# Attention with three PSUM tiles for transposes in turn, and VectorE's eviction put ahead of its bias and maximum

### What is the reference?

```python
sim = jnp.einsum('bhid,bjd->bhij', q, k) + bias      # bias is (16, 1024, 1025), one head for each
sim = jnp.where(causal, neg, sim)
attn = jax.nn.softmax(sim, axis=-1)
out = jnp.einsum('bhij,bjd->bhid', attn, v)
out = out.transpose(0, 2, 1, 3).reshape(b, n, HEADS * DIM_HEAD)
return layernorm(out @ Wo, g_out)
```

### What was edited?

The tiles `t` become three, `r` is gone, and pieces take the three tiles in turn, whichever engine evicts them; transposes wait for the piece three before. Evictions are still dealt alternately to ScalarE and VectorE. The transposes of reciprocals (128 to 16 columns) go into the last 128 columns of the tile of job 3's or 19's piece, and the engine that evicts the piece copies them too; that is VectorE as before. In VectorE's iteration m, the pieces of job m now come ahead of the bias and maximum of job m+2.

```diff
+FIRST = ((3, 0), (3, 1), (0, 0), (0, 1))
+RDEN_AT = (3, 19)
...
-    RING, PT_RING = 4, 8
+    RING, PT_RING, SLOTS = 4, 8, 3
...
-        r_ps = core.ps("r", [P, BANK])
-        t_ps = [core.ps(f"t{i}", [P, BANK]) for i in range(2)]
+        t_ps = [core.ps(f"t{i}", [P, BANK]) for i in range(SLOTS)]
...
+        def slot_of(g):
+
+            return g % SLOTS if g >= 0 else (NE + g) % SLOTS
+
+        def slot_emptied(eng, c, g):
+
+            before = g - SLOTS
+            if before < 0:
+                before = max(x for x in range(NE - PRE, NE) if slot_of(x) == slot_of(g)) - NE
+            eng.wait_ge(moved[event(0, before) % 2], emptied(c, before))
...
-            def turn(c, g, m, first, blocks):
-                pe.wait_ge(moved[event(0, g) % 2], emptied(c, g - 2))
+            def turn(c, g, m, first, blocks, at_first):
+                slot_emptied(pe, c, g)
                 for u in range(blocks):
-                    last = nc.tensor.transpose(t_ps[event(0, g) % 2][:, u * P:(u + 1) * P],
+                    last = nc.tensor.transpose(t_ps[slot_of(g)][:, u * P:(u + 1) * P],
                                                sim[m % RING][:, (first + u) * P:(first + u + 1) * P], ident[:, :])
+                if m in RDEN_AT and not (at_first and m < 16):
+                    f = int(m < 16)
+                    last = turn_reciprocals(slot_of(g), c - f, f)
                 last.then_inc(t_ready, 1)
...
-                            pe.wait_ge(moved[event(0, g) % 2], emptied(c, g - 2))
-                            turn_queries(event(0, g) % 2, x, y)
+                            slot_emptied(pe, c, g)
+                            turn_queries(slot_of(g), x, y)
...
+        def move_reciprocals(eng, copy, from_ps, c, f, first=False):
+
+            if not first:
+                eng.wait_ge(rden_out, 16 * (2 * c + f - 1))
+            copy(rden_t[f][:, :], from_ps[0:NQ, 3 * P:4 * P]).then_inc(rden_moved, 1)
...
             def body(c, items, first, last):
                 for m in range(JOBS):
+                    move_pieces(dve, copy, c, items, m, 1, first)
                     if m + 2 < JOBS:
                         add_bias(c, m + 2, items)
                     elif not last:
                         add_bias(c + 1, m + 2 - JOBS)
                     if m % 16 == 14:
                         null_scores(c, m // 16)
-                    move_pieces(dve, copy, c, items, m, 1)
                     if m == 16:
                         reciprocals(c, 0, first)
-                    if m == 19:
-                        move_reciprocals(c, 0, first)
                     if m == 0 and not first:
                         reciprocals(c - 1, 1)
-                    if m == 3 and not first:
-                        move_reciprocals(c - 1, 1, False)
```

More of the change, by code:

```diff
@@ L631, in attend_phase @@
             core.sem(n) for n in ("null_ready", "p0_ready", "den_step", "pool_did", "consts", "ns_ready"))
-        rden_ready, rden_turned, rden_moved, rden_out, rows_in, scaled = (
-            core.sem(n) for n in ("rden_ready", "rden_turned", "rden_moved", "rden_out", "rows_in", "scaled"))
+        rden_ready, rden_moved, rden_out, rows_in, scaled = (
+            core.sem(n) for n in ("rden_ready", "rden_moved", "rden_out", "rows_in", "scaled"))
         bias_in = [core.sem(f"bias_in{f}") for f in range(2)]
@@ L935, in turn_queries, with turn_reciprocals @@
                 last.then_inc(t_ready, 1)
[L937 to L942, removed]
+            def turn_reciprocals(slot, c, f):
+                pe.wait_ge(rden_ready, 2 * c + f + 1)
+                return nc.tensor.transpose(t_ps[slot][0:NQ, 3 * P:4 * P], rden[f][:, :], ident[:, :])
             def weigh(c, step, items):
@@ L963, in _ @@
             pe.wait_ge(split_ready, 1)
[L964 to L968, removed]
+            for k, (p, head) in enumerate(FIRST):
+                if k >= SLOTS:
+                    pe.wait_ge(moved[(k - SLOTS) % 2], NE // 2 + (k - SLOTS) // 2 + 1)
+                turn_queries(slot_of(k - PRE), p, head)
             score(0, 0)
@@ L982, in body @@
                         if kind == "probs":
[L983 to L987, removed]
+                            turn(c, g, m, x, y, first)
                     if m % 4 == 0:
@@ L996, in body @@
                                 pe.wait_ge(split_ready, split_done(c + (m >= 16), int(m < 16)))
-                            pe.wait_ge(moved[event(0, g) % 2], emptied(c, g - 2))
-                            turn_queries(event(0, g) % 2, x, y)
+                            slot_emptied(pe, c, g)
+                            turn_queries(slot_of(g), x, y)
             pairs_loop(pe, body)
             weigh(PAIRS - 1, STEPS - 1, last_plan)
-            turn_reciprocals(PAIRS - 1, 1)
+            slot_emptied(pe, PAIRS - 1, len(last_plan))
+            turn_reciprocals(slot_of(len(last_plan)), PAIRS - 1, 1).then_inc(t_ready, 1)
         def slot_free(eng, c, k):
@@ L1007, in slot_free, with move_pieces @@
             eng.wait_ge(pv_done, weighed(c, step) if k >= PT_RING else weighed(c - 1, step))
-        def move_pieces(eng, copy, c, items, m, mine):
+        def move_reciprocals(eng, copy, from_ps, c, f, first=False):
+            if not first:
+                eng.wait_ge(rden_out, 16 * (2 * c + f - 1))
+            copy(rden_t[f][:, :], from_ps[0:NQ, 3 * P:4 * P]).then_inc(rden_moved, 1)
+        def move_pieces(eng, copy, c, items, m, mine, first):
             for g, kind, k, x, y in events_of(items, m):
                 if event(0, g) % 2 == mine:
+                    from_ps = t_ps[slot_of(g)]
                     if kind == "probs":
@@ L1015, in move_pieces @@
                         eng.wait_ge(t_ready, turned(c, g))
-                        copy(pt[k % PT_RING][:, 0:y * P], t_ps[mine][:, 0:y * P]).then_inc(moved[mine], 1)
+                        if m in RDEN_AT and not (first and m < 16):
+                            f = int(m < 16)
+                            move_reciprocals(eng, copy, from_ps, c - f, f, first)
+                        copy(pt[k % PT_RING][:, 0:y * P], from_ps[:, 0:y * P]).then_inc(moved[mine], 1)
                     else:
                         eng.wait_ge(t_ready, turned(c, g))
-                        copy(qa[y][:, x * BANK:(x + 1) * BANK], t_ps[mine][:, :]).then_inc(moved[mine], 1)
+                        copy(qa[y][:, x * BANK:(x + 1) * BANK], from_ps[:, :]).then_inc(moved[mine], 1)
         def move_first_queries(eng, copy, mine):
             eng.sem_inc(moved[mine], NE // 2)
-            for k, p in enumerate((3, 0)):
-                eng.wait_ge(t_ready, NE + 2 * k + mine + 1)
-                copy(qa[mine][:, p * BANK:(p + 1) * BANK], t_ps[mine][:, :]).then_inc(moved[mine], 1)
+            for k, (p, head) in enumerate(FIRST):
+                if k % 2 == mine:
+                    eng.wait_ge(t_ready, NE + k + 1)
+                    copy(qa[head][:, p * BANK:(p + 1) * BANK], t_ps[slot_of(k - PRE)][:, :]).then_inc(moved[mine], 1)
         @block.scalar
@@ L1061, in body @@
                         null_exps(c, m // 16)
-                    move_pieces(act, copy, c, items, m, 0)
+                    move_pieces(act, copy, c, items, m, 0, first)
                     if m % 16 == 14:
@@ L1109, in reciprocals @@
                 if not first:
-                    dve.wait_ge(rden_turned, r - 1)
+                    dve.wait_ge(rden_moved, r - 1)
                 dve.wait_ge(den_step, r + 1)
                 nc.vector.reciprocal(rden[f][:, :], half(den, f)).then_inc(rden_ready, 1)
[L1114 to L1119, removed]
             move_first_queries(dve, copy, 1)
@@ L1132, in body @@
                         null_scores(c, m // 16)
-                    move_pieces(dve, copy, c, items, m, 1)
                     if m == 16:
                         reciprocals(c, 0, first)
-                    if m == 19:
-                        move_reciprocals(c, 0, first)
                     if m == 0 and not first:
                         reciprocals(c - 1, 1)
-                    if m == 3 and not first:
-                        move_reciprocals(c - 1, 1, False)
             pairs_loop(dve, body)
             reciprocals(PAIRS - 1, 1)
-            move_reciprocals(PAIRS - 1, 1)
+            dve.wait_ge(t_ready, turned(PAIRS - 1, len(last_plan)))
+            move_reciprocals(dve, copy, t_ps[slot_of(len(last_plan))], PAIRS - 1, 1)
 def output_phase(nc, keep, big, l):
```

### Where does the old version spend its time?

The page is one execution under the profiler, slowest core; times in us unless marked ns, Lnnn a source line. Parts: engine busy times, 40 slices in busy tenths (PEclk is TensorE's granted clock), DMA queues, the critical chain, the costliest instruction groups (busy, mean ns, idle before and its releaser), DMA issues. The chain is left out here.

```text
span 2083.3 us, 36322 instructions
## 1 busy us (share of the span) xinstructions
PE 1611.5 (77%) x12252; PEld 1331.7 (64%) x12252; DVE 1224.0 (59%) x2737; ACT 877.5 (42%) x1911; POOL 461.1 (22%) x458
## 2 busy tenths in 40 slices
PE   1377688888888859399968648888888886939988
PEld 0134577777777748377754347777777775737776
DVE  5633466666666634577774526666666664347776
ACT  1121466666666630222214226666666664012222
POOL 1000433333333210100000163434244320110000
PEclk9688799999999989699988769999999999969998
DMA  2097232223233300300000001111111111020000
GB/s 82 7 101 95 84 89 89 83 84 88 79 90 91 98 22 0 101 1 1 1 1 0 6 30 47 42 46 35 50 51 39 47 36 43 2 76 1 11 11 21
DMA packets 53161, 97.95 MB, mean 47 GB/s; under 512 B 5826, under 2 KB 32082, under 8 KB 53076
## 3 DMA queue, kind: packets, MB, share of 16 engines
q1 hardware_dynamic: 53076, 96.84, 17.9%
HBM read 85.03 MB, written 11.80 MB: 46 GB/s over the span
## 5 line engine op out<-in xcount | busy, mean ns | idle before, releaser
L1097 DVE CUSTOM_DVE_ANT_0 attend_sim<-attend_s,attend_bias,attend_ns 128x384 f32<-128x384 f32 (+7 forms) x384 | 313.0, 815 | 286.2 <-PE attend_s L918 231.5
L925 PE MATMUL attend_t<-keep_ident,attend_sim 128*128 128x128 f32 x2304 | 340.9, 275 | 127.3 <-DVE attend_pt L1075 126.0
L1034 ACT ACTIVATE attend_sim<-attend_sim,attend_nmax 128x1024 f32<-128x1024 f32 (+7 forms) x512 | 395.5, 774 | 69.6 <-DVE attend_nmax L1097 63.9
L925 PEld LDWEIGHTS attend_t<-keep_ident,attend_sim 128*128 128x128 f32 x2304 | 271.3, 141 | 187.1 <-issue 159.8
L1029 ACT ACTIVATE attend_pt<-attend_t 128x512 f32<-128x512 f32 (+3 forms) x384 | 188.7, 491 | 293.2 <-PE attend_t L925 292.8
L918 PE MATMUL attend_s<-layer_ka,attend_qa 128*128 128x512 f32 (+2 forms) x768 | 273.5, 410 | 14.4 <-POOL attend_qb L836 11.9
L958 PE MATMUL attend_o<-attend_pt,layer_v 128*64 128x128 f32 x4608 | 279.8, 275 | 1.9 <-DVE attend_pt L1075 1.9
L958 PEld LDWEIGHTS attend_o<-attend_pt,layer_v 128*64 128x64 f32 x4608 | 249.0, 137 | 23.5 <-issue 23.5
L1075 DVE COPY attend_pt<-attend_t 128x512 f32<-128x512 f32 (+3 forms) x384 | 212.8, 554 | 27.1 <-PE attend_t L925 22.3
L918 PE MATMUL attend_s<-layer_kb,attend_qb 128*128 128x512 f32 (+2 forms) x768 | 228.0, 351 | 0.0
L1097 DVE CUSTOM_DVE_ANT_0 attend_sim<-attend_s,keep_square,attend_ns 128x1024 f32<-128x1024 f32 (+3 forms) x128 | 104.3, 815 | 100.7 <-PE attend_s L918 77.5
(11 more groups left out here) (205 smaller groups left out, 2507.2 us busy)
## 6 DMA issues: line engine op xcount, KB each, us to landing
attend_rows<-scratch SPq DMA_DIRECT2D x32, 512.0 KB
bias_table<-early_table SPq DMA_DIRECT2D x1, 9216.0 KB, 95.6
attend_bias<-in_fside_16xSxS SPq DMA_DIRECT2D x8, 1024.0 KB, 6.5
keep_square<-bias_table SPq DMA_DIRECT2D x8, 1024.0 KB, 5.1
attend_bias<-in_fside_16xSxS SPq DMA_DIRECT2D x8, 896.0 KB, 4.8
attend_bias<-in_fside_16xSxS SPq DMA_DIRECT2D x8, 768.0 KB, 6.1
attend_bias<-bias_table SPq DMA_DIRECT2D x8, 768.0 KB, 4.3
attend_bias<-in_fside_16xSxS SPq DMA_DIRECT2D x8, 640.0 KB, 4.2
```

The costliest lines, as they stand in the source:

```text
L925: last = nc.tensor.transpose(t_ps[event(0, g) % 2][:, u * P:(u + 1) * P], sim[m % RING][:, (first + u) * P:(first + u + 1) * P], ident[:, :])
L1034: nc.scalar.activation(sim[m % RING][:, 0:width], sim[m % RING][:, 0:width], ACT.Exp, bias=nmax[:, t:t + 1], scale=-1.0, accum_out=rsum[:, ...
L1097: nc.vector.tensor_tensor_reduce(sim[m % RING][:, 0:width], s_ps[short][:, 0:width], tile, -1.0, ns0[:, t:t + 1], ALU.add, ALU.min, nmax[: ...
```

### What were the times without the change?

| what | before |
|---|---|
| median of 3 executions | 2081.03 us (2080.59 to 2084.66) |
| profiled execution, its own time | 2085.13 us |
| profiled execution, span | 2083.3 us |
| mean granted TensorE clock | 0.925 |
| PE busy | 1611.5 us, 77% |
| DVE busy | 1224.0 us, 59% |
| ACT busy | 877.5 us, 42% |
| POOL busy | 461.1 us, 22% |

### What was predicted before the run?

The prediction took TensorE to set the pace in the attention loops. From 2081 us it added 51 for the later bias and took off 13 for the third tile, about 2119, shaded to 2115 us; 8 times in 10 between 2090 and 2136.

### What happened to the run time?

About level: a run takes 0.44% more time than it did.

The changed kernel takes 2091.99 us (median of 8 executions, 2090.2 to 2096.53), the kernel before in the same comparison 2084.02 us (8 executions, 2080.59 to 2087.05). The ratio is 1.0044, with a 95% interval of 1.0031 to 1.0057: slower by 8 us, and the interval leaves 6 to 12 us. The profiled execution took 2090.2 us, its span is 2088.4 us and its mean granted clock 0.927, against 2083.3 us and 0.925 before. The predicted 2115 us was too high.

A forecast was written before the change was run, and what follows sets the result against it.

The forecast's parts named there:

- TensorE's wait for the eviction: Attention loops, ahead of job 3's transposes: 126.0 us in 128 quads, about 1.0 us each; the change removes it.
- the long scores would win nothing: Quad shown: eviction, bias and hand-overs from 567.5 give 569.6; the next long scores began at 569.36 before.
- The price of the later bias: Job 4's transposes start 0.6 us later in the quad shown, on average 0.4, times 128 quads: 51 us.
- the quad read: The one quad priced in rows: job 4's transposes were to start at about 571.0 instead of 570.39.
- The chain: VectorE's eviction 0.69, bias 1.28, hand-overs 0.05 to 0.1, then ScalarE's exponential 1.15 and accumulator read 0.20, before job 4's transposes.
- the average over widths: Delay of job 4's transposes with narrower tiles, estimated at 0.5 down to 0.1 us, on average 0.4.
- The gain of the third tile: Between the two query transposes: the third tile alone saves the 0.21 us wait, 64 times, 13 us.
- The sum: Whole kernel: 2081 + 51 - 13, about 2119 us, taken as 2115 because hand-overs may be shorter than estimated.
- The start: The time of the kernel before, from which the prediction summed: 2081 us.
- The direction: Whole kernel: slower by over 0.2%, chance 0.82; within 0.2% 0.04, faster by over 0.2% 0.14.
- The strongest way to the other side: Bias hides behind short scores and transposes; a quarter of 126 us won net, about 2050 us; no chance of its own.

### Why was the prediction right in direction and wrong in size?

**The main cause.** The changed kernel is 8 us slower because a gain of 75 us and a loss of 82 us nearly cancel. The gain is the third tile: with three tiles and VectorE's old order (the bias of a job ahead of the copy of the job two before it) the kernel took 2009.5 us, 75 us less than before (2084.35), as TensorE no longer waits for VectorE's copy ahead of its transposes. The loss is the new order: with the copy put ahead of the bias everywhere, as in the change, the kernel took 2092.0 us, as the bias now waits for the transposes and for the copy, and TensorE waits for the bias. This loss sits at one job in four: with the copy ahead everywhere except after the third job of each four, the kernel took 2002.9 us; with the copy ahead only there, 2085.2 us (one execution). There the bias starts 1.24 us after the third job's transposes begin instead of 0.35 us. Of these 0.9 us, 0.6 are the copy, and 0.3 are time in which VectorE waits for the transposes that it is to copy.

**The step that TensorE's wait for the eviction goes, and that the bias, now behind the eviction, holds TensorE.** Right. The wait of 126.0 us ahead of the transposes went to nearly nothing, and a wait of 112.4 us for the bias came ahead of the scores. The prediction said that the long scores would win nothing; in the quad of 1024-key jobs that it read they ran 2.58 us after the third job's transposes began, against 2.51 before.

**The price of the later bias: the transposes of the next four's first job start 0.6 us later in the quad read, 0.4 us on average, times 128 quads, 51 us.** This is the step that failed. The mechanism was right, the size double: in that quad it is 0.32 us (3.86 against 3.54 us from the third job's transposes to those of the job two behind it), and over all it is 0.22 us a quad. In 124 quads of the two layers, the stretches from the transposes of a quad's third job to the next values' matmuls grew by 27 us in all. Two errors are in it. The chain was too long: the prediction summed a copy of 0.69, a bias of 1.28 and hand-overs to 2.1 us, and took 1.4 us from there to the transposes, an exponential of 1.15, its accumulator read of 0.20 and a hand-over. The trace of the changed kernel has 1.95 us from the start of the copy to the start of the scores, and 1.28 us from there to the transposes. The bias starts 0.08 us before the copy's recorded end, and the accumulator read 0.10 us before the exponential's, where the prediction had put them end to end. And the average over widths was a guess. By the width of the next four's first job, the median loss in this stretch is 0.38 us (1024 keys), 0.39 and 0.35 (896), 0.27 and 0.25 (768), 0.13 and 0.04 (640), and -0.01 for the quad that ends a pair. There the next four's first job is again of 1024 keys, but this stretch, up to its transposes, took 4.00 us already before, more than the 3.54 in the quad read. The prediction had priced one quad in rows, one with nearly the largest loss.

**The gain of the third tile: the wait between two sets of transposes of queries, 0.21 us, 64 times, 13 us.** Also mis-sized: the stretches from the values' matmuls to the transposes of the third job, which hold the transposes of queries, shrank by 22 us. Where the short job has one block, the stretch went from 4.42 to 4.10 us, where it has three, from 4.79 to 4.31. In this second case ScalarE's copy, which the second four transposes waited for, takes 0.49 us instead of 0.28, and the wait was 0.42 us instead of 0.21. The prediction had read the row of the narrow case. Nor did it see that the new order alone would lengthen this wait: with two tiles and the new order the kernel took 2140 us, 56 more than before, 12 of them in this stretch. Taken part by part, the third tile on top of the new order is therefore worth 48 us and not 13, and on top of the old order 75.

**The sum.** 2081 + 51 - 13 gave 2119, shaded to 2115. With the measured terms, + 27 - 22, it is 5 us above the kernel before, as in the two profiled executions; the medians are 8 us apart. The start was 3 us low as well: the kernel before took 2084 us in the comparison. Both errors pushed the same way, and the time lies just inside the range of 2090 to 2136 us by its median. The direction, held at 0.82, was in part luck: two terms of over 20 us differ by 5 us with the forecast sign, and the prediction was off by 24 us in one and by 9 us in the other.

**The strongest way to the other side**, 2050 us if the bias hides behind the short scores and transposes, did not come with the copy ahead of the bias. It is what happens when the copy stays behind: from the third job's transposes to those of the job two behind it, quads of 640-key jobs then take 2.25 us, and 3.14 with the changed order. The prediction never priced the third tile with the old order, where the whole gain was.

The Trainium skill, Perfetto Trace Analysis, section Optimizing Tensor Performance (Matmuls), advises that independent groups of matmuls rotate through different PSUM banks, so that the evacuation of one overlaps the next group's matmuls. The runs agree: two tiles made three gave 75 us with VectorE's old order, and 48 us with the new one.

### What carries over to other kernels?

A further buffer and an earlier eviction are two cures for the same wait. Here, with the buffer in place, the eviction was no longer urgent, and moving it forward delayed what stood behind it on its engine, by its own time and by the time that the engine waited for its input. Before a reordering on an engine, ask for each operation that is moved back what TensorE will wait for next, and when; here that was the bias of the next long job, which frees a PSUM tile and starts an exponential. When a change has two parts, time each alone: here the third tile alone gave -75 us, the order alone +56 us, and both together +8 us. And where the difference of two costs decides, read both in every shape of the loop and not in one.

### What did the runs show of the hardware?

These are figures of one quad of the changed kernel's trace. Two operations one behind the other on one engine took less than the sum of their recorded times: VectorE's copy and the bias behind it start 0.61 us apart, where the copy is recorded with 0.69 us, and ScalarE's accumulator read starts at 568.85, 0.10 us before the recorded end of the exponential (567.80 + 1.15 = 568.95).

From one engine to the next, ScalarE's exponential starts 0.05 us after the recorded end of the bias (566.48 + 1.27 = 567.75, start 567.80), and TensorE's transposes of its result start 0.06 us after the recorded end of the accumulator read (568.85 + 0.19 = 569.04, start 569.10). The first figure stays within 0.01 us wherever ScalarE waits for a bias; the second goes up to 0.14 us in other quads. So the hand-overs between engines were of the size that the prediction had assumed (0.05 to 0.1 us), and its chain was too long mainly because two operations of the same engine overlap by 0.08 and 0.10 us, where it had them end to end.
